# Four more pairs of scan tiles in one run each, and the mixing product half a group earlier on TensorE

### What is the reference?

```python
def fp_step(y_prev):
    x_tilde = (x - y_prev) @ W_mix.T + y_prev
    bc = _shift1(y_prev) @ W_bc.T
    Bt = bc_normalize(B0 + bc[..., :D_STATE])
    Ct = bc_normalize(C0 + bc[..., D_STATE:])
    y = _selective_scan(x_tilde, delta, A, Bt, Ct, D)   # h = exp(dt*A)*h + (dt*u)*B; y = sum(h*C) + D*u
    return layer_norm(y)
y_star = jax.lax.fori_loop(0, FP_ITERS, lambda i, y: y + STEP * (fp_step(y) - y), y0)
y = fp_step(y_star)          # nine evaluations in all
```

### What does the change do?

The tuple `PAIRS`, used in chunks 1 to 3, grows from pairs 0-3 and 12-15 to 0-3, 8-11 and 12-15, now written as three blocks; the tiles that hold the carried states for these blocks grow with it, and so do the counts that wait for them. `P_MIX`, the place of `mix_y` in TensorE's list, goes from (5, 0), between the two pairs of group 5, to (4, 2), after group 4 and its reduction, ahead of both pairs of group 5. It holds for all four chunks.

```diff
-P_BACK, P_FORTH, P_BC, P_MIX, P_REP = ((1, 2), (3, 2), (4, 1), (5, 0), (7, 0))
+P_BACK, P_FORTH, P_BC, P_MIX, P_REP = ((1, 2), (3, 2), (4, 1), (4, 2), (7, 0))
...
-PAIRS = (0, 1, 2, 3, 12, 13, 14, 15)
+BLOCKS = (0, 8, 12)
+PAIRS = tuple(m + k for m in BLOCKS for k in range(4))
...
-        hca = sb("hca", [128, 2, 4, EV, NB])
-        hcaT = sb("hcaT", [4 * EV * NB, 2, 128])
+        hca = sb("hca", [128, len(BLOCKS), 4, EV, NB])
+        hcaT = sb("hcaT", [4 * EV * NB, len(BLOCKS), 128])
...
-            return 2 * c + 4 * max(c - 1, 0)
+            return 2 * min(c, 1) + (4 + NB * len(BLOCKS)) * max(c - 1, 0)
...
-                    for x, m0 in enumerate((0, 12)):
+                    for x, m0 in enumerate(BLOCKS):
...
-                every = decay[:, :, b, 1, 0:1] if c == 0 else                     decay[:, :, b, 1, 0:1].rearrange("p (x m) o -> p x (m o)", x=4)[:, 0:4:3, :]
-                V.memset(every, 0.0).then_inc(hca_in, 1)
+                for m in (slice(0, 4), slice(8, 16)) if c else (slice(0, 16),):
+                    V.memset(decay[:, m, b, 1, 0:1], 0.0).then_inc(hca_in, 1)
...
-                    for x in range(2):
+                    for x in range(len(BLOCKS)):
```

More of the change, by code:

```diff
@@ L692, in carry_out @@
                     act.wait_ge(hca_T, c)
-                    A(hcaT[:, :, :].rearrange("p k m -> p (k m)"), mm[0:4 * EV * NB, 1, 64:320], ACT.Copy).then_inc(hca_ok, 1)
+                    A(hcaT[:, :, :].rearrange("p k m -> p (k m)"), mm[0:4 * EV * NB, 1, 64:64 + 128 * len(BLOCKS)], ACT.Copy).then_inc(hca_ok, 1)
                 form(c * UC + 1, 1, carry_out if c else None)
@@ L1087, in states @@
                         first_states(c)
-                        dve.wait_ge(hca_in, states_before(c) + 4)
+                        dve.wait_ge(hca_in, states_before(c) + NB * len(BLOCKS))
                     restart(1, c)
@@ L1580, in states_T @@
                 def states_T():
-                    pe.wait_ge(hca_in, states_before(c) + 4)
+                    pe.wait_ge(hca_in, states_before(c) + NB * len(BLOCKS))
                     pe.wait_ge(m_step, c * UC + 2)
-                    for x in range(2):
+                    for x in range(len(BLOCKS)):
                         last = TR(mm[0:4 * EV * NB, 1, 64 + 128 * x:192 + 128 * x],
```

### Where does the old version spend its time?

The page is one execution under the profiler, slowest core; times in us unless marked ns, Lnnn a source line. Parts: engine busy times, 40 slices in busy tenths (PEclk is TensorE's granted clock), DMA queues, the critical chain, the costliest instruction groups (busy, mean ns, idle before and its releaser), DMA issues.

```text
span 2010.0 us, 46957 instructions
## 1 busy us (share of the span) xinstructions
PE 1719.2 (86%) x14448; PEld 1259.3 (63%) x14448; DVE 1841.2 (92%) x3060; ACT 1581.0 (79%) x4185; POOL 1581.1 (79%) x1294
## 2 busy tenths in 40 slices
PE   5888888888898999887988999887989998887984
PEld 3556656655666666665666666665666666655884
DVE  4899999997999999988899999998999999996565
ACT  5888888878888888868788888868888888853453
POOL 1898999985788888875788888875888888873674
PEclk8999999989999999989899999989999999998998
DMA  2000000000000000000000000000000000023013
GB/s 54 1 1 0 0 0 0 0 0 1 1 0 0 0 0 0 0 1 1 1 0 0 0 0 0 0 1 1 2 0 0 0 0 0 0 75 110 27 51 95
DMA packets 25810, 21.25 MB, mean 11 GB/s; under 512 B 6166, under 2 KB 22316, under 8 KB 25740
## 3 DMA queue, kind: packets, MB, share of 16 engines
q1 hardware_dynamic: 22988, 14.74, 2.5%
q0 software_dynamic: 2752, 5.64, 1.0%
HBM read 15.46 MB, written 4.92 MB: 10 GB/s over the span
## 4 chain that ended last, share of the span: by engine, by line
PE 34%; DVE 14%; ACT 11%; POOL 9%; issue 8%; DVEq 1%; DMA 1%; POOLq 0%; ACTq 0%; SPq 0%
PE ups L1448 13%; DVE hring L955 7%; POOL gring L399 6%; PE yps L1425 6%; PE mm L1388 4%; ACT U L487 3%; ACT nrm L563 2%; ACT decay L545 2%; PE mm L1380 2%; DVE hring L965 2%; POOL y_rows L448 1%; PE ups L1454 1%; POOL U L441 1%; DVE xD L849 1%; PE mm L1405 1%
## 5 line engine op out<-in xcount | busy, mean ns | idle before, releaser
L399 POOL TENSOR_TENSOR gring<-hring,crep 128x1024 f32<-128x1024 f32 x576 | 1363.7, 2367 | 235.8 <-DVE hring L965 149.2
L487 ACT ACTIVATE U<-v,Bn 128x256 f32<-128x256 f32 x2176 | 896.6, 499 | 0.0
L955 DVE TENSOR_TENSOR_SCAN hring<-decay,hcar,ups 128x512 f32<-128x512 f32 x663 | 794.0, 1261 | 15.5 <-PE ups L1448 15.5
L1448 PE MATMUL ups<-ident,U 128*128 128x128 f32 x4608 | 733.0, 285 | 17.9 <-ACT U L487 6.3
L1448 PEld LDWEIGHTS ups<-ident,U 128*128 128x128 f32 x4608 | 555.3, 151 | 229.4 <-issue 152.4
L965 DVE TENSOR_TENSOR_SCAN hring<-decay,hcar,ups 128x256 f32<-128x256 f32 x978 | 663.8, 729 | 32.8 <-PE ups L1448 16.6
L1425 PE MATMUL yps<-gring,sel 128*32 128x256 f32 x4608 | 373.6, 397 | 116.9 <-POOL gring L399 114.5
L1425 PEld LDWEIGHTS yps<-gring,sel 128*32 128x32 f32 x4608 | 91.6, 109 | 220.0 <-POOL gring L399 175.9
L1388 PE MATMUL mm<-imix,yT 128*128 128x256 f32 x544 | 129.0, 380 | 0.0
L1454 PEld LDWEIGHTS ups<-ident,hcaT 72*128 72x128 f32 x816 | 125.9, 195 | 0.0
L1454 PE MATMUL ups<-ident,hcaT 72*128 (+1 forms) x816 | 116.2, 212 | 0.0
(11 more groups left out here) (252 smaller groups left out, 2117.9 us busy)
## 6 DMA issues: line engine op xcount, KB each, us to landing
decay<-in_We SPq DMA_DIRECT2D x12, 384.0 KB, 6.8
decay<-in_We SPq DMA_DIRECT2D x12, 192.0 KB, 6.6
gring<-y_rows SPq DMA_DIRECT2D x8, 256.0 KB, 4.6
xmid<-in_hidden SPq DMA_DIRECT2D x8, 128.0 KB, 3.1
h_rows<-U SPq DMA_DIRECT2D x4, 256.0 KB, 3.5
out<-xmid SPq DMA_DIRECT2D x8, 128.0 KB, 1.9
U<-h_rows,nx POOLq DMA_INDIRECT x43, 2.8
y_rows<-U,nx POOLq DMA_INDIRECT x43, 2.3
```

The costliest lines, as they stand in the source:

```text
L399: nc.gpsimd.tensor_tensor(gring[:, g % 4, :, :], hring[:, g % 4, :, :], crep[:, b, q:q + 1, :].to_broadcast([128, 4, T]), ALU.mult).then_i ...
L487: last = A(U[:, q, tt, :, 32 * n:32 * n + 32], v[:, b, tt, :].rearrange("p (k d) -> p k d", k=8), ACT.Copy, scale=Bn[:, b, tt, 4 * q + n:4 ...
L955: V.tensor_tensor_scan(hring[:, g % 4, 2 * k:2 * k + 2, :].rearrange("p j t -> p (j t)"), decay[:, tile // 2, b, :, :].rearrange("p j t -> ...
L1448: last = MM(ups[:, bank, at:at + 128], U[:, q, tt, 4 * blk + j, :], ident[:, :], start=True, stop=not state, is_transpose=True, skip_group ...
```

### How fast was the old version?

| | |
|---|---|
| time, median of 3 runs | 2007.07 us (2006.34 to 2007.79) |
| the profiled execution: time, span | 2011.77 us, 2010.0 us |
| VectorE (DVE) busy | 1841.2 us, 92% of the span |
| TensorE matmuls (PE) busy | 1719.2 us, 86% |
| GpSimd (POOL) busy | 1581.1 us, 79% |
| ScalarE (ACT) busy | 1581.0 us, 79% |
| scans of 512 positions (DVE L955) | x663, 1261 ns each |
| scans of 256 positions (DVE L965) | x978, 729 ns each |
| mixing product (PE L1388) | x544 |
| one-column state matmuls (PE L1454) | x816 |

### Did it help?

The edit cost 4.3% of the run time.

The changed kernel takes 2092.89 us (median of 4 runs, 2091.01 to 2094.72), against 2006.87 us before on the same chip: a ratio of 1.0428, 95% interval 1.0412 to 1.0445. It is slower by 86 us, on the forecast side, but by nearly twice the forecast 46 us.

What follows compares the result with a forecast made beforehand. The prediction took VectorE to bound the loops and summed 2007 - 21.6 (longer runs) + 1 (building states) + 68 (stall) = 2054 us. It predicted 2053 us, range 2020 to 2068.

Steps and rivals of the forecast that it cites:

- VectorE is the bound in the loops: In the loops the change touches, VectorE, busy all 250.00 us of a chunk 2 window, gains from less work and pays waits fully.
- TensorE can't come to the product sooner: At the mixing product's new place, TensorE cannot arrive earlier, because it follows the layer norm's chain from the same unit's statistics.
- The longer runs save 0.42 us a unit: In chunks 1 to 3, four more whole pairs save 0.42 us in each of 51 units, 21.6 us in all.
- VectorE stalls for pair 10's inputs: With the product first, pair 10's inputs come 1.06 us after VectorE wants them, in 64 units: 68 us.
- In chunks 1 to 3 VectorE comes to pair 10 later and TensorE does too: In chunks 1 to 3 VectorE arrives a little later, TensorE too by new state matmuls, so the same 1.06 us stall.
- TensorE has some room for the state matmuls: The state matmuls added by four more whole pairs fall to TensorE, which has some room; no cost was given.
- Building the states costs VectorE about 1 us in all: Building the carried states for the added pairs costs VectorE about 1 us over the whole kernel.
- The strongest way to the other side: PSUM banks and waits let TensorE run ahead, or the product fills a wait: about 1987 us; chance of faster 0.13.
- The sum: Over the whole kernel, 2007 - 21.6 + 1 + 68 = 2054 us, with 2053 us given as the prediction.

### Why was the prediction right in direction and wrong in size?

The main cause of the measured outcome is TensorE's order. The mixing product now stands ahead of the inputs of pair 10, VectorE comes to that pair before they are there, and waits. The changed kernel took 86 us more than the kernel before. With only the product put back, and twelve pairs still scanned whole, it took 2003.78 us against 2008.14 of the kernel before beside it; with only the product moved, and eight pairs, 2074.46 us. In the changed kernel VectorE's first scan behind the product came 1.47 us late in a unit of chunk 0 and 1.67 us late in one of chunk 2.

- **VectorE is the bound in the loops, so what makes it wait costs in full, and what shortens its list gains.** The first half is right. The idle time ahead of its 512-position scans that transposes ended rose by 100.7 us (15.5 to 116.2). The same idle time ahead of its 256-position scans fell by 4.0 us (16.6 to 12.6), and its busy time by 14.8. That leaves 81.9 us, and the span grew by 81.2. The second half is not: being busy for 250.00 of 250 us did not mean that a shorter list would gain in full, as the third point shows.
- **TensorE can't come to the product sooner, since it follows the layer norm's chain.** It came no sooner: in chunk 0 the transposes behind group 4's reduction began 310.66 - 302.84 = 7.82 us after the unit's statistics before, and the product in that place begins 327.45 - 319.63 = 7.82 us after them. That the layer norm's chain is what holds it there was not tested by itself.
- **The longer runs save 0.42 us a unit, 21.6 us in all.** The size was right for VectorE's list, seen in the changed kernel's units of chunk 2 (1.67 us lost and 1.26 us longer). Taken as a gain that the kernel would keep in the old order, it was wrong: with twelve pairs and the product in its old place 3.4 us came, 0.08 us in the unit read. The other 0.33 us of about 0.41 turned into a wait of 0.19 for the product and one of 0.14 for pair 11's inputs: TensorE reached the end of the product 0.53 us later than before.
- **VectorE stalls for pair 10's inputs, behind the moved product, for 1.06 us in each of 64 units, 68 us.** This is the step that failed: the wait was the right one, and its size was wrong. It measured 1.47 us in chunk 0 and 1.67 us in chunk 2, 16 x 1.47 + 48 x 1.67 = 104 us. Less the 21.6 us that the longer runs save this gives 82 us, beside the measured 86. The larger part of the miss is the hand-over from TensorE to VectorE. The forecast added the product's weight loads (1.60 us) to the transposes' duration (0.66 us), 2.26 us from the product's start to the scan. It was 330.12 - 327.45 = 2.67: the transposes' matmuls started 1.84 us after the product (329.29), not 1.60, since the matmuls trail the loads; four of them take 0.60 (from 312.88 in the unit of chunk 0 before, where they stand alone), so they end at 329.89; and the scan started 0.23 us behind that. The same hand-over costs 0.41 us in all 64 units, 26 us.
- **In chunks 1 to 3 VectorE comes to pair 10 later and TensorE does too, so the stall is the same.** Not quite, and this is the smaller part of the miss. VectorE wants pair 10 there 9.33 us after the statistics instead of 9.02, but its inputs let it start at 11.00 instead of 10.49: three state matmuls cost TensorE 0.51 us. The difference is 0.20 us in 48 units, 10 us. With the 26 us of the hand-over that is 36 of the 40 us between the forecast 2053 and the measured 2092.89 us.
- **TensorE has some room for the state matmuls.** Wrong in this stretch. TensorE's matmuls were busy for 86% of the span before, but what is added to its list from group 4's inputs to pair 11's reaches VectorE. Without the four added pairs' state matmuls the changed kernel took 2067.4 us, about 27 us less.
- **Building the states costs VectorE about 1 us in all.** Small, as forecast: six more operations of 0.2 us each and 1.4 us more idle time ahead of them, 2.6 us in all.
- **The strongest way to the other side, TensorE running ahead so that pair 10 is never late (1987 us).** It did not happen: in 250 us of each of the four chunks, 10 to 11 units, VectorE waited for transposes 10 or 11 times. Nor was 1987 us to be had in the old order, where twelve pairs took 2003.78 us.
- **The sum.** Its terms add up to 2054 us and the forecast says 2053; nothing hangs on the 1 us.

The two parts of the change don't add: alone they are -3.4 and +67 us, together +86. In the moved order what pairs 8 and 9 save only lengthens the wait for pair 10, and what the state matmuls add to TensorE's list ahead of pair 10 is added to that wait.

On the hand-over, the Trainium skill's page Perfetto Trace Analysis, section Tensor Engine Instruction (MATMUL, LD_WEIGHTS), says that the end shown for a matmul is computed from its size, and that the signal to other engines comes after it, once the results are written. The trace agrees: VectorE started 0.23 us behind the end worked out above for the transposes it waited for. The Trainium skill's page Perfetto Trace Analysis, section Identifying the Most-Contended Engine, says to optimize the engine with the highest occupancy first, and to judge TensorE's headroom by the share of its peak rate that it reaches and by the share of time that its weight loads take. Here VectorE was busy for 92% of the span before, and TensorE's weight loads for 63%. With the product in its old place VectorE was relieved of about 0.41 us in a unit of 22.75, and 0.08 us of it became time saved. So the shares name where time is spent, and the measurement shows that in this stretch TensorE stood right behind VectorE all the same.

### What carries over to other kernels?

Before moving a piece of work up in an engine's in-order list, write down for each consumer when it wants what the list delivers and when it gets it: the piece that is moved gains its whole distance, and everything it passes loses the piece's whole duration, plus the hand-over to the engine that waits. Where two engines meet with no slack in one stretch, work taken from one by giving a little to the other brings only what the second has to spare in that stretch, whatever its share of busy time over the whole kernel; read it from start to start in one period, since such small waits can be missing from the idle columns.

### What did the runs show of the hardware that was not expected?

- In this kernel the matmuls trail their weight loads by more behind the mixing product than behind transposes. In the product, four matmuls in eight records, the loads took 1.59 us and the matmuls 1.99, and the first transposes behind it were loaded at 329.07 and started at 329.29, 0.22 us later. That is in the changed kernel's unit of chunk 0 that begins at 319.63; behind the four transposes just ahead of it the difference was 0.10 us (319.25 and 319.35).
- A state matmul, which adds one column, costs TensorE more of its list than the transpose of a 128 x 128 block. It shows as two records, whose loads take 0.30 us together, and three of them came with inputs later by 0.51 us, 0.17 each. A transpose shows as one record, and eight in a row took 0.86 us of loads in the kernel before (from 308.25), 0.11 each.
- A delay of VectorE by 0.19 us behind TensorE (`v` 0.26 us behind `rn` instead of 0.07) leaves a gap of 0.09 us between its records and no idle mark in the timeline.
